# Two graph-attention layers on one core: a DMA turns the mask chunks of ten steps in place of seven, and ScalarE makes the masks one chunk at a time

## The chip, the cores and the metric

The kernel runs on one core of one Trainium2 chip. The metric is device time of one execution in microseconds; the median of several executions is compared. Engines: TensorE (PE; its weight loads are PEld), VectorE (DVE), ScalarE (ACT), GpSimd (POOL), SyncE (SP), and 16 DMA engines.

## The reference, cut to what matters

Two graph-attention layers over N = 4096 nodes with 128 features, both with the same 4096 x 4096 int32 adjacency matrix, each followed by a residual and a layer norm:

```
h = inlayer2 @ W.T + b;  f1 = h @ w1 + b1;  f2 = h @ w2 + b2
logits = leaky_relu(f1[:, None] + f2[None, :])          # slope 0.01 (layer 0), 0.2 (layer 1)
coefs = softmax(logits where adj > 0, axis=-1)          # an empty row gives the mean
vals = coefs @ inlayer                                  # layer 1: elu(coefs @ (x @ W))
x = layernorm(x + vals)                                 # after each layer
```

The softmax of a sum of a row term and a column term is taken apart: a weight is mask * max(row factor, column factor) times a scale, so no exponential of a 4096 x 4096 matrix is computed.

## The kernel before, in words

**Tiling.** The 4096 target rows are four groups of 1024 (GROUPS). One group in one layer is a segment of 32 tiles of 128 source rows; 2 layers x 4 groups = 8 segments. Per tile VectorE makes a 128 x 1024 weight tile from the row factors, the column factor and the mask bytes (one SCALAR_TENSOR_TENSOR, `make_weights`, line 952 or 956), and TensorE multiplies it with the tile's 128 x 128 values (`products`, line 1302; the profile shows four MATMUL records per tile). VectorE may be at most four tiles ahead of TensorE in segments 0 to 4 (RING = 4), since it waits for `products_done` of the tile that used its place.

**Masks.** The mask has to be transposed: the weights want source rows on partitions, the adjacency has target rows there. Four tiles are a step; 8 steps are a segment, 32 steps hold all masks, and each step has two chunks (chunk n belongs to step n // 2) of 1 MB of int32. Masks are made in layer 0 alone (segments 0 to 3) and kept as bytes in `mask_t` for layer 1. A chunk goes this way:

- SyncE loads it in two halves of 512 KB (`load_chunk`, line 366) into one of three places (SLOTS = 3). The load of chunk n waits until the mask of chunk n - 3 is made.
- ScalarE makes 8-bit masks of it in two halves of about one microsecond each (`make_mask`; line 587, or line 581 for chunks that a DMA turns).
- TensorE transposes it as four 128 x 128 words (`turn_mask`, line 1219), two steps ahead of its use: during step s it turns the chunks of step s + 2, one behind the second tile and one behind the fourth. ScalarE then copies it from PSUM to `mask_t` (`store_mask`, line 605). There are two mask buffers and two PSUM buffers, so the mask of the k-th such chunk waits until the (k-2)-th is turned.
- Or a DMA transposes it straight into `mask_t` (`turn_by_dma`, line 377, in SyncE's queue behind the load of the chunk three further on). `BY_DMA` lists the steps whose two chunks go this way. They have four buffers (TO_TURN = 4). Neither TensorE nor a copy of ScalarE is needed.

**ScalarE's queue in layer 0** is a loop over chunks n = 4 to 63, an order written out by hand. For a chunk that TensorE turned: store it, then `make_next(n)`: make the mask two such chunks on, and at once all DMA-turned chunks that follow it directly. For a DMA-turned chunk: nothing. Behind that, at fixed n within a segment g, stand the row-block jobs of the segment before: `store_r1` at n = 16g + 2, `keep_agg` at 16g + 3 and 16g + 4 (copy the finished sums out of PSUM, line 670), `load_r` at 16g + 5, `normalise` at 16g + 9 and 16g + 12 (line 676), `make_factors` at 16g + 13 and 16g + 15.

**Who waits for those jobs.** TensorE transposes the kept sums behind tile 1 and tile 4 of a segment (`turn_agg`, line 1321). VectorE adds them up behind tiles 7 and 13, and `shift_rows` behind tiles 10 and 16 (line 1044) waits for GpSimd's `make_rstd` (line 497); that of the second block waits for `normalise` of the first, since both use one buffer. `score_rows` (line 1053) follows behind tiles 17 and 23.

Of the kernel before, what the change touches and what calls it, by code (L numbers as in the profile page):

```python
# [6 lines left out]
def gat_resnorm_pair_kernel(  # L7
# [42 lines left out]
    K = 4  # L50
# [6 lines left out]
    CHUNKS = 2 * STEPS  # L57
# [11 lines left out]

    LAG = 16  # L70

    BY_DMA = (8, 11, 14, 17, 20, 23, 26)
    TO_TURN = 4

    ctx = ExitStack()
    with ctx:
# [3 lines left out]
        def sem(name):  # L80
            return ctx.enter_context(nc.semaphore(name))
# [166 lines left out]
        products_done = sem("products_done")  # L248
# [57 lines left out]
        def by_dma(n):  # L306
            return n // 2 in BY_DMA

        def of_kind(n):

            return len([m for m in range(n) if by_dma(m) == by_dma(n)])
# [240 lines left out]
        def _(act):  # L552
# [18 lines left out]
            def make_mask_half(n, h):  # L571

                act.wait_ge(adj_loaded[n % SLOTS][h], 16 * (n // SLOTS + 1))
                at = of_kind(n)
                if by_dma(n):
                    if at == 0:
                        act.wait_ge(s1_kept, BLOCKS // 2)
                    if at >= TO_TURN:
                        act.wait_ge(dma_turned[at % TO_TURN], 16 * (at // TO_TURN))
                    pairs = to_turn[:, at % TO_TURN, :].rearrange("p (s i e) -> p s i e", s=2, e=2)  # L580
                    A.activation(pairs[:, :, h * BLOCK // 2:(h + 1) * BLOCK // 2, :],  # L581
                                 flat(adj_in[:, n % SLOTS, 2 * h:2 * h + 2, :]).rearrange("p (i s e) -> p s i e", s=2, e=2),
                                 ACT.Relu, scale=BIG, saturate=False).then_inc(mask_made, 1)
                    return
                if at >= 2:
                    act.wait_ge(mask_turned, at - 1)
                A.activation(mask[:, at % 2, h * 2 * BLOCK:(h + 1) * 2 * BLOCK],  # L587
                             flat(adj_in[:, n % SLOTS, 2 * h:2 * h + 2, :]), ACT.Relu, scale=BIG, saturate=False
                             ).then_inc(mask_made, 1)

            def make_mask(n):
                make_mask_half(n, 0)
                make_mask_half(n, 1)

            def store_mask(n):
                step, u = divmod(n, 2)
                g, q = divmod(step, BLOCKS)
                at = of_kind(n)
                act.wait_ge(mask_turned, at + 1)
                if n == 2 * (GROUPS - 1) * BLOCKS:  # L600
                    act.wait_ge(filled_made, BLOCKS // 2)
                if n == 2 * STEPS - 4:
                    for b in range(TO_TURN):
                        act.wait_ge(dma_turned[b], 16 * (2 * len(BY_DMA) // TO_TURN + (b < 2 * len(BY_DMA) % TO_TURN)))
                A.activation(mask_t[:, g, q, u * BLOCK:(u + 1) * BLOCK], turned[at % 2][:, :], ACT.Copy).then_inc(mask_stored, 1)  # L605
# [25 lines left out]
            def make_r0():  # L631
                act.wait_ge(r_args_made, 1)
                A.activation(factor_r0, factor_r0, ACT.Exp, scale=k0).then_inc(r_factors_made, 1)

            def store_r0():
                act.wait_ge(r_turned, 1)
                A.activation(r_tiles, misc[1][0:TILES, 0:P], ACT.Copy).then_inc(r_tiles_kept, 1)
                act.wait_ge(r_tiles_kept, 1)
                act.dma_start(r_dram[0].rearrange("(t p) -> t p", p=P), r_tiles).then_inc(r_stored[0], 16)

            def keep_w1_t():
                act.wait_ge(w1t_done, 1)
                A.activation(w1_t, misc[0][:, 0:P], ACT.Copy).then_inc(w1t_kept, 1)

            def load_r(seg):

                layer, g = divmod(seg, GROUPS)
                if seg >= 2:
                    act.wait_ge(weights_ready, (seg - 1) * TILES)
                if layer == 0:  # L650
                    act.wait_ge(r_stored[0], 16)
                else:
                    act.wait_ge(r_stored[1], 16)
                act.dma_start(r_rows[:, seg % 2, :],
                              r_dram[layer, g * GROUP:(g + 1) * GROUP].partition_broadcast(P)
                              ).then_inc(r_loaded[seg % 2], 16)

            def load_resid(e):
                act.wait_ge(normed_stored[e % 2], 16 * (e // 2))
                act.wait_ge(scores_made, 2 * (e - 1))  # L660
                act.wait_ge(sum_added, K * (e - 1))
                act.dma_start(flat(rows[e % 2][:, :, :]), x_v[e]).then_inc(resid_loaded[e % 2], 16)

            def keep_agg(e):
                act.wait_ge(products_done, done_block(e))
                if e >= 1:
                    act.wait_ge(agg_turned, e)
                if e % 2 == 0 and 2 <= e <= BLOCKS:
                    act.wait_ge(scores_made, 2 * e)
                A.activation(agg[:, :], acc[e // 2 % 2][e % 2][:, :], ACT.Copy).then_inc(agg_kept, 1)  # L670

            def normalise(e):
                tiles = rows[e % 2] if e < BLOCKS else rows1[e % 2]
                act.wait_ge(shift_n_made, e + 1)
                for s in range(K):
                    ins = A.activation(tiles[:, s, :], tiles[:, s, :], ACT.Identity, bias=shift_n[:, s:s + 1],  # L676
                                       scale=rstd[:, s:s + 1])
                ins.then_inc(normed_made, 1)
                act.wait_ge(normed_made, e + 1)
                if e < BLOCKS:  # L680
                    act.dma_start(x1_v[e], flat(tiles[:, :, :])).then_inc(normed_stored[e % 2], 16)
                else:
                    act.dma_start(out_v[e - BLOCKS], flat(tiles[:, :, :])).then_inc(out_stored[e % 2], 16)
# [10 lines left out]
            def store_r1(g):  # L694
                act.wait_ge(r1_turned, g + 1)
                if g >= 1:
                    act.wait_ge(r_stored[1], 16 * g)
                A.activation(r1_tiles[:, :], misc[1][0:GROUP // P, 0:P], ACT.Copy).then_inc(r1_kept, 1)
                act.wait_ge(r1_kept, g + 1)
                act.dma_start(r1_v[g], r1_tiles[:, :]).then_inc(r_stored[1], 16)  # L700
# [11 lines left out]
                    A.activation(values[:, t, 1:D], tiles[:, s, 1:D], ACT.Copy, scale=factor_b[1][:, t:t + 1])  # L712
                A.activation(values[:, K * b:K * b + K, 0], factor_b[1][:, K * b:K * b + K], ACT.Copy).then_inc(values1_ready, 1)

            def make_next(n):

                by_tensor = [m for m in range(CHUNKS) if not by_dma(m)]
                at = of_kind(n) + 2
                if at < len(by_tensor):
                    m = by_tensor[at]  # L720
                    make_mask(m)
                    while m + 1 < CHUNKS and by_dma(m + 1):
                        m += 1
                        make_mask(m)

            store_mask(2)
            store_mask(3)
            make_mask(4)
            make_mask(5)
            for n in range(4, CHUNKS):  # L730
                if not by_dma(n):
                    store_mask(n)
                    make_next(n)
                g, at = divmod(n, 2 * BLOCKS)
                if n == 11:
                    make_r0()
                if n == 12:
                    store_r0()
                if n == 10:
                    keep_w1_t()  # L740
                if n == 14:
                    load_r(1)
                if g >= 2 and at == 2:
                    store_r1(g - 2)
                if g >= 1:
                    if at == 3:
                        keep_agg(2 * g - 2)
                    if at == 4:
                        keep_agg(2 * g - 1)
                    if at == 5:  # L750
                        load_r(g + 1)
                    if at == 9:
                        normalise(2 * g - 2)
                    if at == 12:
                        normalise(2 * g - 1)
                    if at == 13:
                        make_factors(2 * g - 2)
                        if 2 * g >= X_BLOCKS:
                            load_resid(2 * g)
                    if at == 15:  # L760
                        make_factors(2 * g - 1)
                        if 2 * g >= X_BLOCKS:
                            load_resid(2 * g + 1)
# [667 lines left out]
```

## Time and profile before

| | us |
|---|---|
| median of 3 runs | 519.89 |
| lowest, highest | 517.86, 523.39 |
| the profiled execution | 517.42 |
| its span, first to last instruction | 515.6 |
| PE busy | 491.5 (95%) |
| DVE busy | 430.6 (84%) |
| ACT busy | 232.4 (45%) |
| mean granted TensorE clock | 0.985 of full speed |

The profile is of one execution. Its own time is 1.8 us above its span and 2.5 us below the median. "Idle before" is the time in which an engine stood still ahead of an instruction, with what ended it.

### The profile page before, as it was taken

What the parts mean: (1) busy time and instruction counts of PE and PEld (TensorE: products, weight loads), DVE (VectorE), ACT (ScalarE), POOL (GpSimd) and SP (SyncE); (2) the same over time, 40 slices, a digit from 0 to 9 for tenths busy, and PEclk for the clock granted to TensorE, in tenths of its full rate; (3) what the DMA queues carried; (4) which work ended last, traced back from release to release, by engine and by line L of the source; (5) the groups of instructions that cost most, each with busy time, mean ns of one, the idle gap of its engine ahead of it and who ended that gap; (6) DMA issues with size and microseconds to landing.
All of it is one profiled execution on the core that took longest, in us unless ns stands there. A gap on an engine that the chain in (4) does not pass through costs nothing.

```text
span 515.6 us, 4880 instructions
## 1 busy us (share of the span) xinstructions
PE 491.5 (95%) x1391; PEld 235.3 (46%) x1391; DVE 430.6 (84%) x870; ACT 232.4 (45%) x418; POOL 137.1 (27%) x107
## 2 busy tenths in 40 slices
PE   8899998997999999999999999999999999999991
PEld 5545544443445444444444444444444444444440
DVE  5789798596968998679987999799988999699434
ACT  3878766448477585927773232023102111023132
POOL 1199994004200231010400633013101130022111
PEclk8999999899999999999999999999999999999996
DMA  8999999949698999988721000101020011001100
GB/s 292 387 387 386 361 327 325 338 162 339 228 334 278 354 307 284 362 293 288 242 99 43 0 20 20 43 0 41 1 81 0 3 40 41 0 1 42 41 20 21
DMA packets 58344, 88.04 MB, mean 171 GB/s; under 512 B 17801, under 2 KB 18382, under 8 KB 58318
## 3 DMA queue, kind: packets, MB, share of 16 engines
q1 hardware_dynamic: 54448, 80.42, 47.1%
q10 hardware_dynamic: 3870, 7.31, 3.9%
q8 instruction: 11, 0.18, 0.1%
q14 instruction: 15, 0.12, 0.1%
HBM read 79.83 MB, written 4.23 MB: 163 GB/s over the span
## 4 chain that ended last, share of the span: by engine, by line
PE 86%; ACT 4%; DMA 3%; DVE 3%; issue 2%; SPq 1%; POOL 0%; POOLq 0%; ACTq 0%; DVEq 0%
PE acc L1302 78%; PE turned L1219 4%; ACT mask L587 2%; DMA mask_t<-in_x_dram 2%; ACT mask_t L581 1%; DVE weights L956 1%; PE misc L1333 1%; DMA adj_in<-in_adj_dram 1%; PE acc L1284 1%; DVE agg L1053 1%; PE misc L1321 1%; SPq L410 1%; SPq L366 1%; ACT mask_t L605 0%; ACT rows L676 0%
## 5 line engine op out<-in xcount | busy, mean ns | idle before, releaser
L1302 PE MATMUL acc<-weights,values 128*128 128x512 f32 x736 | 330.4, 595 | 4.1 <-DVE weights L956 3.9
L956 DVE SCALAR_TENSOR_TENSOR weights<-r_rows,factor_t,mask_t 128x1024 f32<-128x1024 f32 x144 | 191.3, 1364 | 31.8 <-PE acc L1302 24.2
L1302 PEld LDWEIGHTS acc<-weights,values 128*128 128x128 f32 x736 | 135.1, 191 | 153.9 <-issue 143.6
L1302 PE MATMUL acc<-mask_t,values 128*128 128x512 f32 x272 | 119.0, 592 | 0.0
L587 ACT ACTIVATE mask<-adj_in 128x1024 fp8e4<-128x1024 int32 x100 | 101.0, 1050 | 5.6 <-DMA adj_in<-in_adj_dram 5.6
L1302 PEld LDWEIGHTS acc<-mask_t,values 128*128 128x128 f32 x272 | 51.4, 190 | 63.1 <-issue 59.7
L497 POOL TENSOR_TENSOR rstd<-variance,half_neg 128x4 f32<-128x4 f32 x16 | 28.6, 1788 | 175.7 <-DVE variance L1040 147.3
L956 DVE SCALAR_TENSOR_TENSOR mask_t<-r_rows,factor_t,mask_t 128x1024 f32<-128x1024 f32 x52 | 68.6, 1372 | 0.8 <-PE acc L1302 0.8
L605 ACT ACTIVATE mask_t<-turned 128x512 f32<-128x512 f32 x50 | 29.7, 594 | 73.9 <-PE turned L1219 71.9
L952 DVE SCALAR_TENSOR_TENSOR weights<-r_rows,factor_t,mask_t 128x1024 f32<-128x1024 f32 x40 | 50.6, 1301 | 4.9 <-PE acc L1302 4.1
L676 ACT ACTIVATE adj_in<-adj_in,shift_n,rstd 128x128 f32<-128x128 f32 x28 | 11.5, 482 | 74.0 <-DVE shift_n L1044 74.0
L512 POOL TENSOR_TENSOR adj_in<-adj_in 128x512 f32<-128x512 f32 x7 | 13.5, 1927 | 113.1 <-ACT adj_in L803 113.1
L466 POOL TENSOR_SCALAR values<-mask_t,factor_b 128x127 f32<-128x127 f32 x24 | 38.1, 1599 | 9.4 <-DMA mask_t<-in_x_dram 9.4
L1219 PEld LDWEIGHTS turned<-ident,mask 128*128 128x128 f32 x200 | 24.9, 141 | 25.8 <-issue 24.6
L670 ACT ACTIVATE agg<-acc 128x512 f32<-128x512 f32 x15 | 8.9, 594 | 58.2 <-PE acc L1302 42.7
L507 POOL TENSOR_TENSOR x_sum<-x_sum,rows 128x128 f32<-128x128 f32 x31 | 26.8, 865 | 25.2 <-ACT rows L676 23.4
L1219 PE MATMUL turned<-ident,mask 128*128 128x128 f32 x200 | 30.1, 273 | 0.0
L581 ACT ACTIVATE mask_t<-adj_in 128x1024 fp8e4<-128x1024 int32 x28 | 29.6, 1132 | 0.0
L952 DVE SCALAR_TENSOR_TENSOR mask_t<-r_rows,factor_t,mask_t 128x1024 f32<-128x1024 f32 x16 | 20.2, 1281 | 3.5 <-PE acc L1302 3.5
L1053 DVE SCALAR_TENSOR_TENSOR agg<-rows,u_rows 128x128 f32<-128x128 f32 x64 | 19.6, 358 | 1.6 <-ACT rows L676 1.3
L676 ACT ACTIVATE rows<-rows,shift_n,rstd 128x128 f32<-128x128 f32 x32 | 13.1, 481 | 5.6 <-DVE shift_n L1044 5.6
L803 ACT ACTIVATE adj_in<-adj_in,recip 128x128 f32<-128x128 f32 x28 | 8.9, 390 | 11.4 <-DVE recip L1082 11.4
(165 smaller groups left out, 249.5 us busy)
## 6 DMA issues: line engine op xcount, KB each, us to landing
adj_in<-in_adj_dram SPq DMA_DIRECT2D x128, 512.0 KB, 6.5
mask_t<-in_L_gnn_inlayer_dram SPq DMA_DIRECT2D x8, 256.0 KB, 4.8
r_rows<-r_dram ACTq DMA_DIRECT2D x4, 512.0 KB, 6.2
x_dram<-rows ACTq DMA_DIRECT2D x8, 256.0 KB, 4.6
adj_in<-x_dram SPq DMA_DIRECT2D x8, 256.0 KB, 2.6
out_dram<-adj_in ACTq DMA_DIRECT2D x7, 256.0 KB, 2.0
mask_t<-in_x_dram SPq DMA_DIRECT2D x3, 512.0 KB, 8.6
values<-x_dram SPq DMA_DIRECT2D x6, 256.0 KB, 5.2
```

The lines of the kernel that those rows point to most:

```text
L466: G.tensor_scalar(values[:, t, 1:D], x_in[:, t, 1:D], x_in[:, t, 0:1], factor_b[0][:, t:t + 1], ALU.subtract, ALU.mult).then_inc(values_by ...
L497: G.tensor_tensor(rstd[:, :], variance[:, :], half_neg[:, :], ALU.pow).then_inc(rstd_made, 1)
L507: G.tensor_tensor(x1_sum[:, :], x1_sum[:, :], rows[e % 2][:, s, :], ALU.add).then_inc(sum_added, 1)
L581: A.activation(pairs[:, :, h * BLOCK // 2:(h + 1) * BLOCK // 2, :], flat(adj_in[:, n % SLOTS, 2 * h:2 * h + 2, :]).rearrange("p (i s e) -> ...
L587: A.activation(mask[:, at % 2, h * 2 * BLOCK:(h + 1) * 2 * BLOCK], flat(adj_in[:, n % SLOTS, 2 * h:2 * h + 2, :]), ACT.Relu, scale=BIG, sa ...
L605: A.activation(mask_t[:, g, q, u * BLOCK:(u + 1) * BLOCK], turned[at % 2][:, :], ACT.Copy).then_inc(mask_stored, 1)
L676: ins = A.activation(tiles[:, s, :], tiles[:, s, :], ACT.Identity, bias=shift_n[:, s:s + 1], scale=rstd[:, s:s + 1])
L952: V.scalar_tensor_tensor(place_of(n).rearrange("p (u i) -> p u i", u=2), r_rows[:, seg % 2, :].rearrange("p (u i) -> p u i", u=2), factor_ ...
L956: V.scalar_tensor_tensor(place_of(n), r_rows[:, seg % 2, :], factor_t[layer][:, jt:jt + 1], mask_bytes(g, q, k, 0, GROUP), ALU.max, ALU.mu ...
L1053: ins = V.scalar_tensor_tensor(agg[:, s * D:(s + 1) * D], rows[e % 2][:, s, :], 1.0, u1_rows[:, k, :], ALU.mult, ALU.mult, accum_out=score ...
L1219: ins = turn(turned[at % 2][:, k * P:(k + 1) * P], words[:, k, :], ident[:, :])
L1302: ins = mm(acc[seg % 2][b][:, :], values[:, jt, :], place_of(n)[:, b * BLOCK:(b + 1) * BLOCK], start=jt == 0, stop=jt == TILES - 1)
```

## The change

Three edits. The list of steps turned by a DMA goes from every third step (7 of 32) to every second (10 of 32), that is from 14 chunks to 20. In ScalarE's loop a chunk that a DMA turns gets a wait in place of the store: until TensorE has done the second (first chunk) or the fourth tile (second chunk) of the step two before it, the same place at which TensorE would have turned it. And masks are made strictly in order of chunks, so many that behind chunk n they reach n + 3 if that one has a place (a DMA-turned chunk always has; a TensorE-turned one is the at most second behind those stored), else n + 2.

```diff
-    BY_DMA = (8, 11, 14, 17, 20, 23, 26)
+    BY_DMA = (8, 10, 12, 14, 16, 18, 20, 22, 24, 26)
     TO_TURN = 4
...
-            def make_next(n):
-
-                by_tensor = [m for m in range(CHUNKS) if not by_dma(m)]
-                at = of_kind(n) + 2
-                if at < len(by_tensor):
-                    m = by_tensor[at]
-                    make_mask(m)
-                    while m + 1 < CHUNKS and by_dma(m + 1):
-                        m += 1
-                        make_mask(m)
+            def has_place(m, n):
+
+                return by_dma(m) or of_kind(m) <= len([c for c in range(n + 1) if not by_dma(c)]) + 1
+
+            def made_behind(n):
+
+                return n + 4 if n + 3 < CHUNKS and has_place(n + 3, n) else min(n + 3, CHUNKS)
...
             for n in range(4, CHUNKS):
-                if not by_dma(n):
+                if by_dma(n):
+
+                    act.wait_ge(products_done, K * (n // 2 - 2) + 2 + 2 * (n % 2))
+                else:
                     store_mask(n)
-                    make_next(n)
+                for m in range(made_behind(n - 1) if n > 4 else 6, made_behind(n)):
+                    make_mask(m)
```

## Rows read from the trace of the kernel before

**Rows 1.** The page: busy time of each engine over the span.

```profile
PE 491.5 (95%) x1391; PEld 235.3 (46%) x1391; DVE 430.6 (84%) x870; ACT 232.4 (45%) x418; POOL 137.1 (27%) x107
```

**Rows 2.** Windows: busy time (instructions) per engine, PEclk, DMA share, GB/s.

```profile
17.00:85.00 68.00, 65.83 (x212) 32.81 (x213) 61.84 (x112) 48.72 (x61) 56.70 (x35) 1.00 1.04 366
85.00:150.00 65.00, 58.92 (x169) 28.05 (x168) 50.24 (x110) 43.28 (x60) 10.78 (x10) 0.97 0.87 274
150.00:215.00 65.00, 64.87 (x195) 31.30 (x194) 56.08 (x111) 44.28 (x63) 10.23 (x10) 1.00 1.00 321
...
281.00:345.00 64.00, 64.00 (x163) 29.22 (x162) 59.68 (x108) 16.28 (x53) 19.63 (x15) 1.00 0.05 17
```

**Rows 3.** Waits of PE: idle us in total, times, longest.

```profile
PE misc L1321 <- ACT agg L670: 4.7, 2, 3.0
PE acc L1302 <- DVE weights L956: 3.9, 4, 1.7
```

**Rows 4.** The chain that ended last, 69 to 100 us: start, us, what.

```profile
79.51 0.44 PE turned L1219 x4
79.95 3.44 PE acc L1302 x8
...
84.35 1.99 ACT mask L587 x2
86.34 1.63 ACT mask_t L581 x2
...
90.94 1.12 PE misc L1321 x4
92.06 4.62 PE acc L1302 x8
...
98.84 0.44 PE misc L1321 x4
```

**Rows 5.** Timeline of ACT, 83 to 98 us.

```profile
83.86 0.60 ACT L605 ACTIVATE mask_t<-turned 128x512 f32<-128x512 f32 x1 [1.39 <-PE turned L1219]
84.35 1.99 ACT L587 ACTIVATE mask<-adj_in 128x1024 fp8e4<-128x1024 int32 x2
86.24 4.17 ACT L581 ACTIVATE mask_t<-adj_in 128x1024 fp8e4<-128x1024 int32 x4
90.31 0.58 ACT L670 ACTIVATE agg<-acc 128x512 f32<-128x512 f32 x1
```

**Rows 6.** Timeline of PE, 80 to 128 us.

```profile
87.31 0.60 PE L1219 MATMUL turned<-ident,mask 128*128 128x128 f32 x4
90.94 1.12 PE L1321 MATMUL misc<-ident,agg 128*128 128x128 f32 x4 [3.03 <-ACT agg L670]
...
111.57 0.60 PE L1219 MATMUL turned<-ident,mask 128*128 128x128 f32 x4
...
123.01 1.98 PE L1302 MATMUL acc<-weights,values 128*128 128x512 f32 x4 [1.38 <-DVE weights L956]
126.67 1.55 PE L1302 MATMUL acc<-weights,values 128*128 128x512 f32 x3 [1.68 <-DVE weights L956]
```

**Rows 7.** Timeline of ACT, 112 to 121 us.

```profile
112.21 0.60 ACT L605 ACTIVATE mask_t<-turned 128x512 f32<-128x512 f32 x1 [1.39 <-PE turned L1219]
112.70 1.99 ACT L587 ACTIVATE mask<-adj_in 128x1024 fp8e4<-128x1024 int32 x2
114.59 4.22 ACT L581 ACTIVATE mask_t<-adj_in 128x1024 fp8e4<-128x1024 int32 x4
118.72 1.63 ACT L676 ACTIVATE rows<-rows,shift_n,rstd 128x128 f32<-128x128 f32 x4
```

**Rows 8.** Timeline of POOL and of DVE, 112 to 123 us.

```profile
120.50 1.01 POOL L497 TENSOR_TENSOR rstd<-variance,half_neg 128x4 f32<-128x4 f32 x1 [16.12 <-ACT rows L676]
...
116.19 1.28 DVE L956 SCALAR_TENSOR_TENSOR weights<-r_rows,factor_t,mask_t 128x1024 f32<-128x1024 f32 x1
121.54 0.23 DVE L1044 SCALAR_TENSOR_TENSOR shift_n<-mean_twice,rstd 128x4 f32<-128x4 f32 x1 [4.06 <-POOL rstd L497]
```

**Rows 9.** Timeline of ACT, 211 to 220 us, and of PE there.

```profile
211.07 2.14 ACT L581 ACTIVATE mask_t<-adj_in 128x1024 fp8e4<-128x1024 int32 x2
...
214.95 1.06 ACT L587 ACTIVATE mask<-adj_in 128x1024 fp8e4<-128x1024 int32 x1 [0.30 <-DMA adj_in<-in_adj_dram]
...
218.92 0.59 ACT L670 ACTIVATE agg<-acc 128x512 f32<-128x512 f32 x1
...
213.83 0.60 PE L1219 MATMUL turned<-ident,mask 128*128 128x128 f32 x4
...
219.56 0.66 PE L1321 MATMUL misc<-ident,agg 128*128 128x128 f32 x4 [1.69 <-ACT agg L670]
```

**Rows 10.** One line's DMAs: SP's issue time (ns min/median/max), then landing us.

```profile
L377 SPq DMA_TRANSPOSE mask_t<-mask_t x14: 1237/2702/4593, 66.1 to 215.1; - x14
...
DMA to landing us min/median/max: 6.5/7.3/11.1
```

**Rows 11.** DMA queue q1 in 97.6:98.6, 92.4:95, 192.2:196.2 and 40:50 us.

```profile
DMA packets 1088, 0.30 MB, mean 295 GB/s; under 512 B 1072, under 2 KB 1072, under 8 KB 1088
DMA packets 1245, 0.62 MB, mean 238 GB/s; under 512 B 1071, under 2 KB 1071, under 8 KB 1245
DMA packets 1251, 0.64 MB, mean 159 GB/s; under 512 B 1075, under 2 KB 1075, under 8 KB 1250
DMA packets 1997, 3.84 MB, mean 384 GB/s; under 512 B 123, under 2 KB 123, under 8 KB 1996
```

**Rows 12.** DMA issues in 85:150 us: count, KB each, median us to landing.

```profile
adj_in<-in_adj_dram SPq DMA_DIRECT2D x32, 512.0 KB, 5.8
r_rows<-r_dram ACTq DMA_DIRECT2D x1, 512.0 KB, 5.9
x_dram<-rows ACTq DMA_DIRECT2D x2, 256.0 KB, 6.1
```

## The prediction

> **What bounds the kernel now.** I read the page's busy times first: TensorE 95%, VectorE 84%, ScalarE 45% [rows 1]. TensorE is the bound, so the next view is the windows, for where its missing 5% lies. From 281 us on it is busy in the whole window, and no mask is made there any more: this part can't change. In the mask part the window 85 to 150 us stands out, with 58.9 us busy in 65; the windows beside it have 65.8 in 68 and 64.9 in 65 [rows 2]. The waits of TensorE then give the causes: 4.7 us for the kept sums (`keep_agg`), 3.9 us for VectorE's weights [rows 3]. The chain and the timelines show their places. There are three.
>
> Place A, start of segment 1. TensorE stands 3.03 us at `turn_agg` [rows 6]. ScalarE stored chunk 19 at 83.86, made one ordinary mask (1.99 us), then two masks for DMA turning in one go (4.17 us), and only then copied the sums at 90.31 [rows 5]. Behind the stall the transposes take 1.12 us where the same four take 0.44 later, and eight matmuls take 4.62 us where they otherwise take 3.44 [rows 4]: TensorE runs at half clock there, the only place of the mask part with a mean clock under 1.00 [rows 2].
>
> Place B, segment 1, 121 to 127 us. TensorE waits 1.38 + 1.68 us for weights [rows 6]. VectorE had stood 4.06 us in `shift_rows`, waiting for GpSimd [rows 8], which had itself waited for `normalise`. That one was ready to go behind chunk 25 but stood behind one ordinary mask and a burst of two, 4.22 us, and started at 118.72 [rows 7].
>
> Place C, start of segment 3. 1.69 us at `turn_agg` again. ScalarE's copy is at 218.92, behind another burst (it ends at 213.1), and a short wait for a load [rows 9].
>
> So what stalls TensorE in this part is not transposing but the order of ScalarE's queue, which puts three masks in a row where DMA-turned chunks come up.
>
> **The change part by part.**
> (1) Six chunks leave TensorE. Each costs it four transposes in 0.44 us of the chain [rows 4]: 6 x 0.44 = 2.64 us, all on the path. Their stores (0.60 us each on ScalarE [rows 7]) go too, 3.6 us of an engine that is 45% busy: nothing by itself.
>
> (2) One mask per chunk. Place A: behind chunk 19 ScalarE now makes chunk 22 alone. Store at 83.86, mask until 86.34, copy done at about 86.9. Chunks 20 and 21 are no longer turned by TensorE, so it reaches `turn_agg` at 87.31, where it turned chunk 20 before [rows 5, 6]. Cover 0.4 us: the 3.03 us go, and with them the half clock, (1.12 - 0.44) + (4.62 - 3.44) = 1.86 us [rows 4, 6]. Should the mask come late by more than the cover, the excess is a stall. Place B: chunk 25 is now DMA-turned; its new wait ends with the fourth tile of step 10, at 111.57 [rows 6], one mask of two halves of a burst's 4.22 / 4 = 1.06 us follows, so `normalise` runs from about 113.8 to 115.4, and GpSimd's 1.01 us end near 116.6. VectorE gets there at 117.47 [rows 7, 8]: its 4.06 us go, and so TensorE's 3.06 us. Late next is VectorE itself, with `score_rows` and one weight tile between, which I see ready about when TensorE asks. Place C: no burst; the same arithmetic as A, chunk 51 still being stored. Of it 1.69 us [rows 9].
>
> (3) The new wait. Behind it in ScalarE's queue stand one mask and then `keep_agg` (chunks 20, 36), `load_r`, `normalise` (25, 41, 28, 44) or `make_factors`. It ends where the store's wait for `mask_turned` ended, so in segment 1 it moves nothing. In segment 2 `normalise` came directly behind earlier work before and now waits for its place, some 4 us later. It then stands to its step as the one of segment 1 does above, with VectorE's score and shift behind it. Price: 0 by segment 1's sum, up to the 3.06 us of place B if that sum is off [rows 6].
>
> (4) The DMA-turned masks are later. Before, such a chunk was masked some three steps ahead; now the second of a pair is masked 2.3 steps ahead. A step is four tiles of 1.72 us, 6.9 us or more. From SyncE's issue to landing a turn takes 6.5 to 11.1 us [rows 10]: 1 to 1.6 steps. Weights are wanted one step ahead at the earliest, and TensorE stands only when VectorE's lead of four tiles is gone. Cover: 0.7 to 1.3 steps, 5 to 9 us. Cost nothing, and if that cover is gone, whatever lateness is left.
>
> (5) Load on the DMA engines and on SyncE. Each window of rows 11 stands for one kind. A lone turn (1072 of 1088 packets) fills the engines for 1.0 us. In the second there are 2.6 us with 174 load packets; at 10 us for 1874 of them (last row) these take 0.9, so 1.7 us. In the dearest, 4.0 - 0.9 = 3.1 us. A chunk of 512 such packets takes 2.7 us [rows 11]. Other traffic in 65 us is one 512 KB and two 256 KB transfers, 2.7 us of engine time; in segments 2 and 3 two more, 4.1 us [rows 12]. Per pair of steps that makes 4 x 2.7 + 2 x turn + 0.9; TensorE needs 8 x 1.72 + 2 x 0.44 = 14.6 us. The two are equal at 1.45 us per turn. I take the mean of the lone and the loaded turn, 1.35 us: demand 14.4 us, 98%. That is tight. Before, it was two such turns in three steps. The loads themselves come more evenly than before, which helps: between the issue of a load and the need for it lie three chunks less a mask, 3 x 3.6 - 2.1 = 8.7 us, against a landing of 5.8 [rows 12]. SyncE's queue: a turn holds it 1.2 to 4.6 us [rows 10], and the load of the next chunk stands behind it, so some loads go out up to 2 us late. I price waits of this kind at a fifth of places A and B together, 1.2 us, between 0 and the whole 6.1 us; nearest to it are the short wait for a load at C and the small slack that is left in the sums above.
>
> The Trainium skill, "Advanced Engine Details and Errata", section "X-Bar Transpose (TRN2)", says that transposing DMAs are as fast as ordinary ones. By that a turn of 256 KB would take 0.7 us, and the DMAs would have clear room. The trace disagrees: its shortest turn is 1.0 us [rows 11].
>
> **Sum.** 2.64 + 3.03 + 1.86 + 3.06 + 1.69 = 12.3 us gained, 1.2 us given back: 11.1 us. The profiled execution goes from 517.4 to 506.3. It was 2.5 us below the median, so the median goes from 519.9 to 508.8. A difference of about 1% (5 us) is what a measurement here can tell from none.
>
> **The rivals.**
> (a) Only half of it: the bursts go, but ScalarE still comes late at segment starts, since the mask ahead of `keep_agg` waits for its load. For it: the cover is 0.4 us, and at place C a load was late already [rows 9]. Against it: ScalarE has idle time ahead of nearly each store (1.39 us [rows 5]). It keeps A's and C's waits with the half clock, 6.6 us, and loses only 5.7: 519.9 - 5.7 = 514.2.
> (b) The stalls move: VectorE, 50 to 56 us busy in 65 [rows 2], has its block work in the middle of segments, and a `normalise` that comes 4 us later in segment 2 makes a new place B there, 3.06 us and, after a stall of 3 us, the half clock's 1.9 us. With (a) beside it: 519.9 - 5.7 + 5.0 = 519.2, no change.
> (c) The DMA engines become the bound. It decides by the time per turn: above 1.45 us each further tenth costs 20 x 0.1 = 2 us, less a cover of 7 us once. The gain of 12.3 us is used up at 1.45 + 19.3 / 20 = 2.4 us. At the dearest row, 3.1 us, the sum is 33 - 7 - 12.3 = 14 us slower: 534. For it: share 1.00 in 150 to 215 already, with turns at every third step [rows 2]. Against it: one turn in the three windows was that dear, and its GB/s was at 159, so the engines stood rather than worked [rows 11].
> The Trainium skill, "VectorE: DVE Perf Modes", "Rules for kernel authors", speaks against the change: transpose 128 x 128 on TensorE when a PSUM destination will do, by DMA otherwise. It will do here, so by this rule the result lies with (c). The trace agrees as to length: 6.5 us to landing against 0.44 us on TensorE, but those 6.5 us have cover.
> (d) It doesn't do what it says: a DMA-turned chunk lands too late in each pair, and VectorE waits for it. It would show as VectorE idle at line 952. With 1 us lost at each of ten steps: 519.9 - 11.1 + 10 = 518.8.
>
> **How the numbers follow.** Forecast 0.62 (504.5 to 512.5); (a) 0.13 (512.5 to 517); (b) 0.09; (c) 0.10; (d) 0.06. The predicted time is the first one's. Low end: 519.9 less all of 12.3 us, with nothing given back, 507.6, and 2 us below for the spread of the medians (lowest run 2.0 us under the median): 505.5. High end: through (a), 517. Faster by over 1% (below 514.7): the forecast, and over half of (a), with a little of the others, 0.73. Within 1%: the rest of (a), (b), most of (d), 0.17. Slower: (c), 0.10.
>
> **What would show it.** Line 1219 has 176 transposes in place of 200, line 377 has 20 turns. TensorE's waits for `agg` fall from 4.7 us to under 1, and for line 956 from 3.9 to about 1. The clock between 85 and 150 us is 1.00. VectorE doesn't wait for `rstd` over 1 us. ScalarE has never more than one chunk's mask (2.1 us) ahead of a copy or `normalise`. Wrong would be: new waits of VectorE at line 952 for a turn (d), ScalarE idle for `adj_in` by many us or a longer segment 2 with a DMA share of 1.0 throughout (c), waits at `turn_agg` again (a), or the 4.06 us at line 1044 in segment 2 (b). The prediction fails outright if steps in the middle of segments 1 to 3 take over 7.8 us without any wait at a segment's start.

## The result and the profile after

| | before | after |
|---|---|---|
| median of 4 runs, us | 519.58 | 504.07 |
| lowest, highest | 517.86, 523.39 | 503.91, 506.21 |
| profiled execution (span) | 517.42 (515.6) | 504.21 (502.4) |

The ratio is 0.9701, 95% interval 0.9642 to 0.9761: 15.5 us faster. Measured again later beside other kernels it was 0.9723 (0.9687 to 0.976), 505.96 against 520.25, 14.3 us. The forecast was 11.1 us and a range down to 505.5. The direction was right, the size too small. The first median lies below the range, the second inside it: executions of one kernel differ by more than the distance between the two.

The page's busy times answer to [rows 1]. TensorE worked 4.2 us less and has 97% of the span.

```profile
PE 487.3 (97%) x1367; PEld 233.4 (46%) x1367; DVE 430.6 (86%) x870; ACT 232.2 (46%) x412; POOL 137.7 (27%) x107
```

The windows answer to [rows 2] (same columns: busy time and instructions per engine, clock, DMA share, GB/s).

```profile
85.00:150.00 65.00, 65.00 (x186) 30.82 (x185) 57.34 (x115) 46.83 (x63) 10.57 (x10) 1.00 1.10 337
150.00:215.00 65.00, 65.00 (x188) 30.83 (x187) 57.52 (x124) 42.84 (x58) 10.92 (x10) 1.00 1.09 353
```

TensorE is busy in the whole of both windows, at full clock. The DMA share went from 0.87 and 1.00 to 1.10 and 1.09 (with 20 steps, below, it is 1.12): those engines are about full now, and yet TensorE waits for nothing of theirs. ScalarE waits for loads, but no longer than before: 2.6 us in all, where it was 5.6.

```profile
ACT mask L587 <- DMA adj_in<-in_adj_dram: 2.6, 7, 1.1
```

The waits of TensorE, which answer to [rows 3], the two largest sums:

```profile
PE turned L1226 <- POOL half_pos L454: 2.2, 1, 2.2
PE acc L1303 <- DVE weights L957: 0.9, 2, 0.4
```

The first lies in the start of the kernel. The wait for the kept sums of layer 0 is gone from the list (4.7 us before), that for weights fell from 3.9 to 0.9.

**Place A**, TensorE and then ScalarE, against [rows 5, 6]:

```profile
83.79 3.60 PE L1303 MATMUL acc<-weights,values 128*128 128x512 f32 x8
87.22 0.60 PE L1322 MATMUL misc<-ident,agg 128*128 128x128 f32 x4
87.66 5.32 PE L1303 MATMUL acc<-weights,values 128*128 128x512 f32 x12
...
83.77 0.60 ACT L605 ACTIVATE mask_t<-turned 128x512 f32<-128x512 f32 x1 [1.21 <-PE turned L1220]
84.26 2.00 ACT L587 ACTIVATE mask<-adj_in 128x1024 fp8e4<-128x1024 int32 x2
86.15 0.59 ACT L670 ACTIVATE agg<-acc 128x512 f32<-128x512 f32 x1
```

ScalarE makes one mask between the store and the copy. The copy ends at 86.74 and TensorE asks at 87.22: the cover is 0.5 us, as worked out (0.4).

**Place B**, ScalarE, GpSimd and VectorE, against [rows 7, 8]:

```profile
106.35 2.15 ACT L581 ACTIVATE mask_t<-adj_in 128x1024 fp8e4<-128x1024 int32 x2 [1.43 <-PE acc L1303]
108.40 1.63 ACT L676 ACTIVATE rows<-rows,shift_n,rstd 128x128 f32<-128x128 f32 x4
...
110.17 1.62 POOL L497 TENSOR_TENSOR rstd<-variance,half_neg 128x4 f32<-128x4 f32 x1 [11.21 <-ACT rows L676]
...
109.64 1.28 DVE L957 SCALAR_TENSOR_TENSOR weights<-r_rows,factor_t,mask_t 128x1024 f32<-128x1024 f32 x1
112.04 0.28 DVE L1045 SCALAR_TENSOR_TENSOR shift_n<-mean_twice,rstd 128x4 f32<-128x4 f32 x1
```

The new wait is seen in the first row, "<-PE acc". VectorE stands 1.1 us for `rstd` in place of 4.06 (from 110.92 to 112.04; the forecast had none), since `normalise` to the end of `rstd` took 3.4 us where 2.8 were reckoned. TensorE does not notice.

**Place C**, start of segment 3, against [rows 9]:

```profile
203.66 1.99 ACT L587 ACTIVATE mask<-adj_in 128x1024 fp8e4<-128x1024 int32 x2
205.56 0.59 ACT L670 ACTIVATE agg<-acc 128x512 f32<-128x512 f32 x1
...
202.53 0.60 PE L1220 MATMUL turned<-ident,mask 128*128 128x128 f32 x4
202.97 3.60 PE L1303 MATMUL acc<-weights,values 128*128 128x512 f32 x8
206.40 0.60 PE L1322 MATMUL misc<-ident,agg 128*128 128x128 f32 x4
```

Where the 13.2 us between the two profiled spans lie can be read off the starts of `turn_agg` in TensorE's timeline. From the first products of segment 1 (83.88 before, 83.79 after) to `turn_agg` of segment 2 it was 72.7 us (to 156.55) and is 62.9 (to 146.72). That is 9.7 us: A 3.03 + 1.86, B 3.06, three of the six chunks 1.3, and 0.5 over. From there to `turn_agg` of segment 3 (219.56, 206.40) it is 3.3 us: C 1.69, three chunks 1.3, and 0.3 over. All later stretches are equal within 0.2 us. So the forecast's 12.3 us came in full in this pair of profiles, nothing was given back, and 0.8 us came on top. Most of that is what a wait costs beside its own length. At place B six tiles take 13.89 us (119.75 to 133.64) where the chain has 10.30 for six without a wait: 3.59 us for 3.06 of waits. At place C it is 1.92 us for 1.69. At place A the sum had it in already: 4.89 us came out.

### The profile page after: what moved, and what is told of

It reads as the page before. It is cut to its first block, busy times and chain, and to the rows that moved or that the text cites. A ratio compares the mean times of both kernels' runs of the same rounds, so it can differ in the third digit from the quotient of the medians.

```text
span 502.4 us, 4828 instructions
## 1 busy us (share of the span) xinstructions
PE 487.3 (97%) x1367; PEld 233.4 (46%) x1367; DVE 430.6 (86%) x870; ACT 232.2 (46%) x412; POOL 137.7 (27%) x107
## 4 chain that ended last, share of the span: by engine, by line
PE 93%; DMA 2%; DVE 1%; SPq 1%; issue 1%; ACT 0%; POOL 0%; POOLq 0%; DVEq 0%; ACTq 0%
PE acc L1303 86%; PE turned L1220 4%; DMA mask_t<-in_x_dram 2%; PE misc L1334 1%; PE acc L1285 1%; PE misc L1322 1%; SPq L410 1%; DVE weights L957 1%; SPq L366 0%; POOL adj_in L548 0%; ACT mask_t L605 0%; POOLq L76 0%; DVE values L891 0%; ACT adj_in L830 0%; PE misc L1403 0%
## 5 line engine op out<-in xcount | busy, mean ns | idle before, releaser
L587 ACT ACTIVATE mask<-adj_in 128x1024 fp8e4<-128x1024 int32 x88 | 88.6, 1049 | 10.0 <-PE acc L1303 7.1
L605 ACT ACTIVATE mask_t<-turned 128x512 f32<-128x512 f32 x44 | 26.2, 595 | 48.6 <-PE turned L1220 47.8
L581 ACT ACTIVATE mask_t<-adj_in 128x1024 fp8e4<-128x1024 int32 x40 | 43.5, 1138 | 10.9 <-PE acc L1303 10.4
L1220 PEld LDWEIGHTS turned<-ident,mask 128*128 128x128 f32 x176 | 21.9, 141 | 22.7 <-issue 20.1
L1220 PE MATMUL turned<-ident,mask 128*128 128x128 f32 x176 | 26.5, 273 | 0.0
```

The lines of the kernel that those rows point to most:

```text
L1220: ins = turn(turned[at % 2][:, k * P:(k + 1) * P], words[:, k, :], ident[:, :])
```

## The experiments

Sixteen runs were made, each beside runs of the kernel before on the same chip. Here are the thirteen that changed something or repeated the changed kernel; the other three are the kernel before again (below). A difference is best read from the ratio; medians of four to six executions can be off by one or two us.

| kernel | median us | before, same batch | ratio (95%) |
|---|---|---|---|
| the list of ten steps alone | 521.77 | 519.66 | 1.0041 (1.0013 to 1.007) |
| the new order alone, seven steps | 509.24 | 519.66 | 0.9829 (0.9791 to 0.9866) |
| `keep_agg` first (places A, C) | 511.49 | 519.66 | 0.9873 (0.9835 to 0.9911) |
| `normalise` first (place B) | 516.20 | 520.00 | 0.992 (0.9891 to 0.995) |
| both first | 509.18 | 520.25 | 0.9798 (0.976 to 0.9835) |
| both first, ten steps | 508.08 | 520.25 | 0.9783 (0.9741 to 0.9824) |
| changed, without the new wait | 504.17 | 520.00 | 0.9701 (0.9654 to 0.9747) |
| changed, 14 steps | 504.52 | 520.00 | 0.972 (0.9666 to 0.9774) |
| changed, 20 steps | 519.15 | 520.00 | 0.9988 (0.9958 to 1.0018) |
| changed, 12 steps (28, 29 added) | 503.50 | 520.25 | 0.9699 (0.9665 to 0.9733) |
| changed, again | 505.96 | 520.25 | 0.9723 (0.9687 to 0.976) |
| `keep_agg` first in segment 1 alone (A) | 513.74 | 518.63 | 0.9899 (0.9856 to 0.9942) |
| `keep_agg` first in segment 3 alone (C) | 517.84 | 518.63 | 0.9964 (0.9937 to 0.9991) |

**The two halves of the change, each alone.** The list alone is the kernel before with

```diff
-    BY_DMA = (8, 11, 14, 17, 20, 23, 26)
+    BY_DMA = (8, 10, 12, 14, 16, 18, 20, 22, 24, 26)
```

> Ten steps turned by a DMA, but ScalarE's masks in the old bursts and without the new wait. Theory Q (the stalls come from the order of ScalarE's queue): only the 24 transposes go, 2.6 us, and stalls of TensorE at the kept sums stay, at other segments too, since now a burst comes in nearly every second step: 514 to 518 us, and TensorE's waits for the kept sums and weights sum to 5 us or more. Rival L (fewer chunks on TensorE are what frees ScalarE): 505 to 508 us with waits under 2 us.

and the order alone is the changed kernel with the old list.

> Seven steps turned by a DMA as before, with the new order of masks and the new wait. Theory Q: all stalls go and the 24 transposes stay: the changed kernel plus 2.6 us, 506.5 to 507.5, waits of TensorE for kept sums and weights under 2 us together. Rival L: 514 us or more, with the stalls at the starts of segments still there. Theory S: its executions lie within 1 us of each other in most cases, as those of the changed kernel.

The list alone is no gain, rather a loss of 0.4% (2.1 us), though 24 transposes are gone; theory Q had expected a gain of 2 to 6 us. Its profile at the start of segment 1, TensorE and then ScalarE:

```profile
98.34 1.12 PE L1321 MATMUL misc<-ident,agg 128*128 128x128 f32 x4 [8.24 <-ACT agg L670]
...
91.63 1.10 ACT L581 ACTIVATE mask_t<-adj_in 128x1024 fp8e4<-128x1024 int32 x1 [1.15 <-DMA adj_in<-in_adj_dram]
92.99 1.10 ACT L581 ACTIVATE mask_t<-adj_in 128x1024 fp8e4<-128x1024 int32 x1 [0.26 <-DMA adj_in<-in_adj_dram]
95.36 1.10 ACT L581 ACTIVATE mask_t<-adj_in 128x1024 fp8e4<-128x1024 int32 x1 [1.27 <-DMA adj_in<-in_adj_dram]
96.70 1.10 ACT L581 ACTIVATE mask_t<-adj_in 128x1024 fp8e4<-128x1024 int32 x1 [0.24 <-DMA adj_in<-in_adj_dram]
97.71 0.58 ACT L670 ACTIVATE agg<-acc 128x512 f32<-128x512 f32 x1
```

Place A's stall grew from 3.03 to 8.24 us. The burst ahead of the copy now waits for its own loads, since a load goes out only when the mask three chunks back is made. A stall of 3.65 us is new at the start of segment 2:

```profile
163.32 1.11 PE L1321 MATMUL misc<-ident,agg 128*128 128x128 f32 x4 [3.65 <-ACT agg L670]
```

Places B and C are gone with the list alone. At B chunk 25 is now turned by a DMA, so `normalise` stands behind the masks of an earlier chunk: it starts 20.4 us after `turn_agg`, where it was 27.8. So the list isn't worthless; its new and longer stalls cost more than it saves.

The order alone gains 10.4 us by the medians of its batch, 8.9 (7.0 to 10.9) by the ratio. It was expected at 506.5 to 507.5 and came at 509.24. Two small stalls stay:

```profile
88.61 0.66 PE L1322 MATMUL misc<-ident,agg 128*128 128x128 f32 x4 [1.03 <-ACT agg L670]
120.65 7.13 PE L1303 MATMUL acc<-weights,values 128*128 128x512 f32 x16 [1.28 <-DVE weights L957]
```

With seven steps the new order still makes two masks in a row behind chunks 19 and 25 (at 84.01, 1.99 us, and 85.91, 2.17 us, then the copy at 87.98). 2.64 us of transposes and 2.3 us of these stalls make 4.9; the kernel with the order alone stands 5.2 us above the changed one, measured in another batch, and the intervals of the two ratios do not overlap. So the list pays only on top of the order, and then takes away more than its transposes.

**The stalls one by one.** In these the old bursts and the old list stay; one job moves ahead of the masks behind its chunk:

```diff
                 if not by_dma(n):
                     store_mask(n)
+                    if g >= 1 and at == 3:
+                        keep_agg(2 * g - 2)
                     make_next(n)
```

(`normalise(2 * g - 2)` with `at == 9` in the second; both in the third. In its old place the job stays only for chunks that a DMA turns.)

> The kernel before, with one thing moved: at each segment's start the first keep_agg goes ahead of the masks behind its chunk, not after them; bursts and list stay. Theory Q: places A and C of the prediction go (3.0 + 1.9 + 1.7 = 6.6 us), place B stays: 511 to 514 us, clock 1.00 around 90 us. Rival M (the stall only moves, since the burst still holds ScalarE for 6 us and the store of chunk 20 or the second keep_agg comes late in its place): 517 to 520 us, with a new wait of 2 us or more at line 1302 or 1321 some steps on.

> The kernel before with one thing moved: the first normalise of each segment goes ahead of the masks behind its chunk. Theory Q: place B goes (VectorE's 4.06 us at shift_rows, TensorE's 3.06 us), A and C stay: 515.5 to 517.5 us. Rival V (VectorE is too late there by itself, since its block work fills it): TensorE's wait for weights stays over 1.5 us and the time within 1 us of before.

> The kernel before with both moves: keep_agg and the first normalise of a segment ahead of the masks behind their chunk; bursts and seven steps stay. If the two places add up (8.2 us and 3.8 us were measured alone): 507 to 509 us, as good as the new order with seven steps (509.2). Rival: the burst behind them makes the next job late, and less than 10 us of the 12 are gained.

The first two lie in theory Q's ranges, the third 0.2 us above its own: 8.2, 3.8 and 11.1 us by medians, and by the ratios 6.6 (4.6 to 8.6), 4.2 (2.6 to 5.7) and 10.5 (8.6 to 12.5). Moving two jobs gives about what the whole new order gives with seven steps. In the profile with both moved TensorE waits no more for kept sums, and for weights 0.9 us as in the changed kernel. By the ratios places A and C cost what the first profile says (6.58 us), and B 4.2 where the profile has 3.59 with the restarts; no interval shows more.

> The kernel before with keep_agg ahead of the masks in segment 1 alone (place A). Both theories have A at 3.0 us of stall and 1.9 us of half clock in every execution: 4.9 us faster, 515 us. Rival F: up to 6.5 us, since C then has only 1.7 of the 8.2 us that both places gave together.

> The kernel before with keep_agg ahead of the masks in segment 3 alone (place C). Theory D (place C costs 1.7 us of stall in some executions and 4 us with half clock in most): 3 to 4 us faster than before, 516 to 517 us. Rival F (C costs 1.7 us as the first profile says, and the rest of the difference is chance at the start of the kernel): 1 to 1.7 us faster, 518 to 519 us.

A is 4.9 us by medians and 5.2 (3.0 to 7.5) by the ratio, as its stall and half clock said. C is 0.8 us by medians and 1.9 us by the ratio (0.5 to 3.3): near rival F, and theory D's 3 to 4 us lies above the medians and mostly outside the interval. Place C isn't a plain burst: behind the burst that ends at 213.1 ScalarE has a store, a mask with a wait for its load, a copy and chunk 51's store at 216.53, and one mask stands directly ahead of the kept sums. Moving the job past that one mask was enough.

**Both moves with ten steps.**

> Both moves, old bursts, ten steps turned by a DMA. Theory J (only the place of those two jobs in ScalarE's queue matters): 504 to 506 us, as the changed kernel. Rival E (with ten steps the masks must be spread: a burst outruns its three load places, ScalarE waits for loads in it, and the next store or kept sum is late, as it was with the list alone): 508 us or more, and ScalarE waits for adj_in by over 10 us.

508.08 us: 12.2 of the 14.3 us that the changed kernel gains in the same batch, and only 1.1 us below the two moves with seven steps, which is within the noise. In segment 1 a stall of 2.88 us stays, and ScalarE waits for loads as rival E has it:

```profile
ACT mask_t L581 <- DMA adj_in<-in_adj_dram: 12.6, 13, 4.2
...
ACT mask L587 <- DMA adj_in<-in_adj_dram: 3.7, 9, 1.6
```

Its executions spread over 5.6 us (505.32 to 510.91), and the intervals of the ratios overlap, so the size of the difference is uncertain; the waits are not.

**The new wait.**

```diff
-                if by_dma(n):
-
-                    act.wait_ge(products_done, K * (n // 2 - 2) + 2 + 2 * (n % 2))
-                else:
+                if not by_dma(n):
```

> The changed kernel without the new wait for products at DMA-turned chunks; everything else as changed. Theory Q (the even order of masks does the work, the wait only keeps ScalarE from running ahead): within 1 us of the changed kernel's 504.1. Rival W (the wait paces the loads: without it two masks follow each other again, loads bunch and kept sums come late): 506 us or more, with a wait of TensorE at line 1319 or so for the kept sums.

504.17 us: the wait is worth nothing either way. ScalarE then waits for loads a little more (3.0 and 1.9 us in all, where it was 2.6).

**How much the DMA engines can take.** Only the list differs from the changed kernel.

> The changed kernel with 14 steps turned by a DMA (8, 9, 11, 12 and so on to 27), 28 chunks. Theory R (the DMA engines have room beyond the prediction's 98%): another 8 x 4 transposes leave TensorE, 3.5 us: 500 to 502 us. Rival C (a turn takes 1.0 to 1.7 us of the DMA engines; with two in three steps turned the demand in three steps of 21.1 us is 16.2 + 4 x 1.35 + 1.3 = 22.9 us): DMA-bound by 1.8 us in three steps for seven such cycles, 12 us less a cover of 7 us: 505 to 510 us.

> The changed kernel with all steps from 8 to 27 turned by a DMA, 40 chunks. Rival C: in one step of 6.9 us the demand is 5.4 + 2 x 1.35 + 0.4 = 8.5 us: 20 x 1.6 us = 32 us less 7 us of cover, less 20 x 0.44 = 8.8 us of transposes: about 520 us, with VectorE idle at line 953 for turned masks. Theory R: 495 to 500 us.

> The changed kernel with steps 28 and 29 turned by a DMA too: there the loads are nearly through and the DMA engines have room. Another 4 x 4 transposes leave TensorE, 4 x 0.44 = 1.8 us: 502 to 502.7 us. Rival: the turns of the last steps share SyncE's queue and the engines with the last loads and those of layer 1, or VectorE waits for them: 504 us or more.

With 20 steps rival (c) of the prediction is there, 519.15 us where the expectation had worked out about 520. Its waits:

```profile
ACT mask_t L581 <- DMA adj_in<-in_adj_dram: 42.5, 37, 3.6
...
DVE weights L953 <- DMA mask_t<-mask_t: 10.1, 3, 3.7
```

and TensorE has 58.5, 57.0 and 59.3 us busy in 65, 65 and 66. Of its waits 6.4 us are for kept sums. With 14 steps the two effects meet: 3.5 us of transposes gone, and TensorE stands 0.99 + 1.62 us for weights that wait for turned masks (VectorE 5.1 us in all). The median is that of ten steps; the demand sum, which had 505 to 510, was a little too dark, and theory R's 500 to 502 us too bright. Twelve steps, with the two added where the loads run out, came at 503.5, against 505.96 for ten in the same batch; 1.8 us were expected. By the lowest executions (503.0 and 503.86) it is 0.9 us, and the intervals of the two ratios overlap: perhaps a little better, not shown.

**How steady the kernels are.**

> The kernel before, unchanged, for the spans and clocks of several of its executions. Theory S (its stalls vary from one execution to the next, since they hang on when loads land and on the half clock that follows a long stall): its own executions differ by 2 us or more, and the longer ones have a lower mean clock than 0.985. Rival O (the median stands 2 us above the profiled execution by a constant offset that the changed kernel has too): executions within 1 us of each other, and no link to the clock.

> The changed kernel once more, beside the next three on the same chip. Theory S (its stalls are gone, so what is left of the spread comes from the start): median 503.5 to 505, most executions within 1 us, against 4 us or more for the kernel before.

> The kernel before once more, one look at its place C. Theory D: a wait for the kept sums of about 2.1 us at the start of segment 3 with a stretch of half clock behind it. Rival F: 1.7 us and full clock.

> As the run before, for one more look: theory D has the half clock at the start of segment 3 in at least one of the two, rival F in none.

The kernel before, run as a kernel of its own, gave 515.42 to 521.56 in ten executions, with mean clocks from 0.983 to 0.992; the fastest has the highest clock, but the slowest has 0.987 and one of 519.4 has 0.983: theory S is right about the spread, the clock is a poor sign of it, and rival O is out. The profiled execution lies 2.2 us below the median in the first set, 0.6 above it in this one, and 0.1 and 0.4 above it in the changed kernel's two: that distance is chance and no property of the kernel. Place C in its four profiles stalled for 1.69, 2.12, 2.26 and 1.68 us, and once there was half clock behind:

```profile
219.86 1.00 PE L1321 MATMUL misc<-ident,agg 128*128 128x128 f32 x4 [2.12 <-ACT agg L670]
227.19 0.60 PE L1321 MATMUL misc<-ident,agg 128*128 128x128 f32 x4
```

7.33 us between the two where the first profile has 5.65: 1.7 us, once in four. Even the half clock of place A isn't always there; behind equal stalls of 3.0 us the same stretch took 7.7, 7.4, 7.8 and, in the fourth, 6.1 us. The start differs too: the first products of segment 1 come at 83.88, 83.93, 83.56 and 86.82. These three things make up the differences of the four spans (515.6, 517.6, 516.0 and 516.9) within 0.2 us; from the second `turn_agg` of segment 3 on all four run alike. The changed kernel isn't steady to 1 us either: 503.86 to 506.56. Its two profiles differ by 2.1 us, and all of that lies in the start, where TensorE waits for the first weights 0.31 us in one and 2.23 in the other. They start 0.7 us later there, and half clock behind the longer wait makes the other 1.4 (six matmuls take 4.22 us for 2.74, with a mean clock of 0.61):

```profile
18.66 1.10 PE L1285 MATMUL acc<-weights,values 128*128 128x512 f32 x2 [2.23 <-DVE weights L965]
```

From there on the two traces run 2.15 us apart to the end.

## Why the prediction was right and where it was wrong

- **What bounds the kernel** (three places where a burst of masks stands ahead of a job that others wait for): shown. Moving one job past the masks takes each place away, with no other edit; at C it is one late mask and not a burst that stands directly ahead.
- **(1) Six chunks leave TensorE, 2.64 us:** there, as two times 1.3 us in the two stretches. That the list helps only on top of the order was not said; alone, it cost 2 us.
- **(2) The order of masks:** A, B and C came as worked out, 9.64 us in the profile. What the prediction put down to the order alone needs the list for its last 2.3 us, since with seven steps two masks in a row still stand ahead at A and B; and B and C would have gone with the list alone.
- **(3) The new wait:** moved nothing, in segment 2 either. The price of 0 was right. VectorE's 4.06 us for `rstd` became 1.1 us, not none.
- **(4) Later turns:** no wait of VectorE for a turned mask, with ten steps. The cover of 5 to 9 us held.
- **(5) Load on the DMA engines: a step that failed.** It put waits at 1.2 us, a fifth of places A and B, with 98% of the time needed for transfers. The engines were busy throughout (share 1.10 and 1.09), so the load was seen rightly, but TensorE waited for none of it: with ten steps each load and turn landed before its use. What was on offer for that, three chunks of lead and a turn two steps ahead, was named in the same paragraph and then not counted. The price was 0.
- **The sum** left out the restart behind the stalls, 0.5 us at B and 0.2 at C. The profiled pair differs by 13.2 us, not 11.1: 1.2 from (5) and 0.9 from here, of which 0.7 is placed.
- **From the profile to the median: the other step that failed, and the larger.** "It was 2.5 us below the median, so the median goes from 519.9 to 508.8" carries the distance of one execution over to the changed kernel as if it were fixed. There the profile lay 0.1 us above the median (504.21 against 504.07). Of the 4.7 us between 508.8 and 504.07 this makes 2.6, the restarts 0.9 and (5) 1.2.
- **The range** took its low end from all of the 12.3 us with nothing returned, and 2 us for the spread. With (5) at nothing the forecast would still have been 507.6 us, above the result. The kernel before spreads over 6 us in ten executions, by its start and by how often half clock follows a stall, which one profile doesn't tell. The remaining 1 to 2 us between 13.2 and the medians' 14.3 to 15.5 lie within that spread, and which part of it they are stays open: place C is not the answer, being worth 0.8 to 1.9 us in the average where the sum had 1.69. That the second profile of the changed kernel took 506.33 us, the forecast's 506.3, is luck: 2.1 us of it lie in its start, which the change doesn't touch.
- **Rivals:** (a) did not come with the change, but both moves with ten steps look like it (a stall of 2.88 us, with ScalarE waiting for loads). (b) and (d) left no wait of TensorE. (c) is real and decides between 14 and 20 steps. The rule named with it, of the Trainium skill, "VectorE: DVE Perf Modes", "Rules for kernel authors", to transpose 128 x 128 on TensorE where PSUM will do, isn't borne out here with ten steps in the new order: a turn lands after 5.6 to 8.2 us and costs the end nothing. In the old order the list cost 2.1 us, and with 20 steps the gain was gone, as by the rule.

## What to carry to other kernels

Read an engine's queue as an order of jobs, and look for a burst of work with slack ahead of a short job that others wait for: an engine 45% busy held up one 95% busy for 10 of 516 us here, and moving two short jobs ahead of the masks was worth most of the gain. Taking work off the bounding engine paid here only after that, and in the wrong order it made the burst, and the stall, longer. A transfer engine at 100% is no bound by itself: ask whether any landing is later than its use. With ten steps none was and the price was nothing; with 14 steps the first were. And one profile is one execution: its distance from the median is no constant to add to a forecast.

## What the runs showed of the hardware

At place A a stall of TensorE of 3.0 us was followed by half clock in three of four executions of the same kernel; at place C stalls of 1.69, 2.12, 2.26 and 1.68 us were followed by it once, behind the one of 2.12. The half clock cost 1.3 to 1.7 us each time. In the first profile the granted clock is 0.50 between 92 and 94 us, that is 1.2 of 2.4 GHz. A transposing DMA of one chunk lands 5.6 to 8.2 us from its issue with the engines full (ten steps), and with 20 steps 6.6 to 12.2 us; it holds SyncE's queue for 1.2 to 3.8 us with ten steps and for 2.1 to 7.9 us with 20. Here is the line's row for ten steps and, below it, for 20:

```profile
L377 SPq DMA_TRANSPOSE mask_t<-mask_t x20: 1237/2226/3760, 66.2 to 202.3; - x20
...
DMA to landing us min/median/max: 5.6/7.3/8.2
```

```profile
L377 SPq DMA_TRANSPOSE mask_t<-mask_t x40: 2113/2464/7883, 66.0 to 225.3; - x40
...
DMA to landing us min/median/max: 6.6/7.3/12.2
```
